# Projections issued as single products between small groups, all engines reordered, in a gated delta-rule kernel on eight cores

## The chip, the cores and the metric

One Trainium2 chip, all eight cores. Each core runs the same program on its own data; nothing is exchanged between them. The time is the device time of the slowest core, in microseconds (us), and the time before is the median of three runs.

## What is computed

Two sequences of 2048 tokens and width 512 go through half a feed-forward layer, an attention block with 16 heads of 128 by 128 and a state that is carried from token to token, and another half of the same feed-forward layer. The attention block, cut to what matters:

```python
q, k, v = (silu(conv4(x @ W.T)) for W in (Wq, Wk, Wv))      # 16 heads of 128
v_hat = einsum('bthk,vk->bthv', k, Wsv)                     # from |v_hat-v|, |.|_1, cosine:
beta, amp = sigmoid(mlp_b(s)), mlp_a(s)                     # two small networks per head and token
g = -exp(A_log) * softplus(k / |k| * amp + dt_bias)         # 128 decays per head and token
def step(S, inp):                                           # over all tokens
    S = S * exp(g_t)[..., None]
    delta = (v_t - einsum('bhk,bhkv->bhv', kn_t, S)) * b_t
    S = S + kn_t[..., None] * delta[..., None, :]
    return S, einsum('bhk,bhkv->bhv', qn_t * scale, S)
o = rms_norm(o) * norm_w * sigmoid(x @ Wg1.T @ Wg2.T + bg2)
return o @ Wo.T
```

All numbers are 32-bit floats.

## The kernel before

**Tiles and slots.** A core owns one tile of 512 tokens of one sequence and goes through the four tiles that end with its own, as the state must be carried to it. The work is 16 heads times 4 tiles, 64 pieces, and each passes through six stages: `project` (query, key and value projections, convolution, sums), `mix` (the two small networks, softplus, decays), `scores` (products of keys in seven levels), `inverse` (a triangular inverse in seven levels), `chunks` (the state, four chunks of 128 tokens in a row) and `finish` (gate and norm, own tile only). `LAG` delays each stage by one slot, so that slot j works on six pieces at once, and there are 69 slots. In one slot of four the piece in a given stage is the core's own tile; then `project` has the query too, `scores` doubles its products, `chunks` reads an output besides, and `finish` runs. Those extras lie in different slots, as the stages lag.

**Order.** Every engine has one loop over the slots in which the steps stand in an order written out by hand. An engine takes its steps strictly in that order, and a step waits on semaphores for the steps of others. `need(engine, signal, signal.at(j, n))` waits for the n-th event of slot j, `upto(j - 1)` for all events of the slots up to j - 1.

**TensorE.** A projection (`project`, L786) has four slices of 128 rows of the width; each 32-bit product counts as two instructions in the trace. So a slot has 16 instructions of L786 for key and value, and 24 where the query is wanted. Before, all of query and key stand in one row after `products(j, 0)`, and the value in two pairs of slices with `level_x(j, 2)` between them. The small groups are `products` (L910, one a level), `level_x` (L923, L950, L973) and `correct` (L936, L962, L984) of the inverse; the chain of a chunk is `read_state` (L1010), then `right_side` on VectorE (L1705), `solve` (L1023), `take_w` on ScalarE (L1362), `write_state` (L1036), `new_state` on VectorE (L1718). Transposes are `spread` (L868), `turn_v` (L879) and `turn_k` (L995); `predict` (L812) has eight products of 128 columns. `hidden` (L846) and `second_layer` (L857) are the small networks, with a Silu of ScalarE between them (`hidden_silu`, L1232), which loads a table first. `out_products` (L1064) form most of the last product by `Wo`, in seven pieces in each of the last four slots.

**VectorE** has the convolution taps (L1475), `scale_up` (L1662 and the rounding L1628, one a level), `invert` and `turn_inverse` (L1684, L1693), and small steps. **GpSimd** has `query_key` (L713), the placing of blocks (L679, L691), two steps of the softplus (L719, L726) and `longer_decays` (L740), which halves a tile of decays seven times. SyncE only issues the loads of weights.

**PSUM.** All 128 by 512 results go through two banks, `wide`. The table `WIDE` gives the order in which they take turns, and `claim` makes TensorE wait until the last but one has been read. The seven levels of scores lie in the banks `low` (levels 0 to 3 and 6) and `high` (4 and 5).

## Time and profile before

| | |
|---|---|
| median of 3 runs | 3112.68 us (3110.98 to 3138.23) |
| profiled execution | 3109.88 us |
| its span, slowest core (5) | 3108.2 us |
| spans of the eight cores | 3099.9 to 3108.2 us |
| busy share of the span: TensorE, VectorE, ScalarE, GpSimd | 82%, 61%, 50%, 19% |
| mean granted clock of TensorE on core 5 | 0.724 of 2.4 GHz |

The profile is of one execution and of its slowest core. TensorE's clock has two levels, 1.2 GHz (0.50 in a row) and 2.4 GHz (1.00); a number between them is a mean over a stretch. Busy time of TensorE is a union of modelled spans: back to back, the next product starts before the last one ends. A slot begins where VectorE has finished the step `features` of the one before.

### The profile page before, as it was taken

How to read it: one execution, taken by the hardware profiler on the slowest of the kernel's cores; microseconds unless marked ns; L12 is line 12 of the kernel's file. 1: busy time of each engine (PE TensorE's matmuls, PEld its weight loads, DVE VectorE, ACT ScalarE, POOL GpSimd, SP SyncE). 2: the span in 40 equal slices, each digit the busy share in tenths (PEclk: the TensorE clock that was granted, in tenths of full speed). 3: DMA queues.
4: the chain of work that ended last, by engine and by line, in shares of the span. 5: the costliest groups of instructions: out<-in, count | busy, mean ns of one | idle time of the engine just before them, and what ended most of it. 6: DMA issues, size and time to landing. Idle time of an engine off the chain costs nothing. (4 is left out here: it accounts for less than half of the span.)

```text
span 3108.2 us, 99748 instructions; the slowest of 8 cores (3099.9 to 3108.2 us)
## 1 busy us (share of the span) xinstructions
PE 2545.9 (82%) x40520; PEld 1771.2 (57%) x40520; DVE 1884.5 (61%) x5571; ACT 1556.7 (50%) x4887; POOL 595.8 (19%) x1155
## 2 busy tenths in 40 slices
PE   4868888878888888888888888888888888888788
PEld 2435565655666566566656655565656555655554
DVE  5556656665666666566666656566666656666652
ACT  2355545554655455455545545554555546554521
POOL 1012112221221122122112212221222112212210
PEclk9976676767767676766767677676767767676789
DMA  3000000000000000000000000000000000000100
GB/s 104 11 1 12 2 13 2 13 2 6 10 2 13 2 13 2 13 2 2 13 2 13 2 13 2 2 13 2 13 2 13 2 2 14 2 2 2 57 3 31
DMA packets 15886, 33.86 MB, mean 11 GB/s; under 512 B 2620, under 2 KB 5448, under 8 KB 15048
## 3 DMA queue, kind: packets, MB, share of 16 engines
q1 hardware_dynamic: 15144, 26.16, 2.6%
q8 instruction: 325, 5.32, 0.7%
q10 hardware_dynamic: 288, 1.31, 0.1%
q14 instruction: 129, 1.06, 0.1%
HBM read 25.11 MB, written 2.36 MB: 9 GB/s over the span
## 5 line engine op out<-in xcount | busy, mean ns | idle before, releaser
L786 PE MATMUL h_ps_wide<-yT,wqkv 128*128 128x512 f32 x1152 | 706.6, 763 | 4.1 <-PEq L86 4.1
L786 PEld LDWEIGHTS h_ps_wide<-yT,wqkv 128*128 128x128 f32 x1152 | 276.6, 257 | 288.7 <-issue 285.0
L679 POOL COPY full<-h_N 32x128 f32<-32x128 f32 x256 | 73.4, 287 | 1620.1 <-DVE h_N L1684 1612.1
L1705 DVE SCALAR_TENSOR_TENSOR h_rhs<-h_vT,h_beta,h_ps_chain 128x128 f32<-128x128 f32 x240 | 82.7, 345 | 354.9 <-PE h_ps_chain L1010 266.6
L1662 DVE TENSOR_TENSOR h_keys<-h_keys,h_decay_up 128x512 f32<-128x512 f32 x384 | 285.8, 744 | 11.3 <-PE h_ps_low L910 9.0
L1309 ACT COPY xl<-h_ps_bt 128x64 f32<-128x64 f32 x256 | 54.7, 214 | 473.1 <-PE h_ps_bt L923 464.1
L1628 DVE TENSOR_SCALAR h_keys<-h_keys 128x512 f32<-128x512 f32 (+2 forms) x640 | 279.0, 452 | 13.8
L910 PE MATMUL h_ps_low<-h_keys 128*32 128x16 f32 (+1 forms) x8704 | 216.8, 212 | 71.7 <-DVE h_keys L1628 59.2
L910 PEld LDWEIGHTS h_ps_low<-h_keys 128*32 128x32 f32 x8704 | 175.2, 135 | 112.5 <-DVE h_keys L1628 74.9
L1684 DVE COPY_PREDICATED h_N<-block_mask,h_ps_bt 128x64 f32<-128x64 uint32 x256 | 62.5, 244 | 252.4 <-PE h_ps_bt L936 248.5
L857 PE MATMUL h_ps_sums<-w,h_hT 128*128 128x4 f32 x256 | 57.5, 330 | 185.4 <-ACT h_hT L1232 182.1
L1010 PE MATMUL h_ps_chain<-h_S,h_keys 128*128 128x128 f32 x480 | 134.3, 370 | 91.5 <-DVE h_S L1718 91.3
L1362 ACT COPY h_w<-h_ps_chain 128x128 f32<-128x128 f32 x256 | 67.9, 265 | 260.0 <-PE h_ps_chain L1023 259.6
L1010 PEld LDWEIGHTS h_ps_chain<-h_S,h_keys 128*128 128x128 f32 x480 | 97.2, 240 | 139.3 <-DVE h_S L1718 107.1
L1023 PE MATMUL h_ps_chain<-h_rhs,full 128*128 128x128 f32 x512 | 169.2, 426 | 2.1 <-DVE h_rhs L1705 1.6
L1036 PE MATMUL h_ps_chain<-h_w,h_kT 128*128 128x128 f32 x512 | 167.4, 421 | 0.7 <-ACT h_w L1362 0.7
L857 PEld LDWEIGHTS h_ps_sums<-w,h_hT 128*128 128x128 f32 x256 | 52.4, 286 | 195.5 <-ACT h_hT L1232 137.7
L936 PE MATMUL h_ps_bt<-h_N,xl 32*32 32x16 f32 x8192 | 135.7, 196 | 21.5 <-ACT xl L1309 21.5
L1475 DVE SCALAR_TENSOR_TENSOR h_keys<-raw,conv_tab,h_keys 128x512 f32<-128x512 f32 x192 | 143.0, 745 | 16.0 <-ACT h_keys L1161 15.8
L1188 ACT ACTIVATE h_unread<-h_sq_e 128x128 f32<-128x128 f32 x512 | 151.5, 298 | 1.9
L1475 DVE SCALAR_TENSOR_TENSOR h_v<-raw,conv_tab,h_v 128x512 f32<-128x512 f32 x192 | 144.1, 751 | 13.4 <-ACT h_v L1161 10.9
L936 PEld LDWEIGHTS h_ps_bt<-h_N,xl 32*32 32x32 f32 x8192 | 109.5, 127 | 68.7 <-ACT xl L1309 30.2
(233 smaller groups left out, 5637.2 us busy)
## 6 DMA issues: line engine op xcount, KB each, us to landing
wqkv<-in_wq SPq DMA_DIRECT2D x16, 256.0 KB, 2.7
wqkv<-in_wk SPq DMA_DIRECT2D x16, 256.0 KB, 3.1
wqkv<-in_wv SPq DMA_DIRECT2D x16, 256.0 KB, 4.7
yT<-in_wo SPq DMA_DIRECT2D x1, 4096.0 KB, 15.1
f_x<-in_x SPq DMA_DIRECT2D x3, 1024.0 KB, 10.7
ffn_w<-in_ffn_w SPq DMA_DIRECT2D x1, 1024.0 KB
bwT_kept<-bwT SPq DMA_DIRECT2D x1, 1024.0 KB, 4.0
x<-in_x SPq DMA_DIRECT2D x1, 1024.0 KB, 15.5
```

The lines of the kernel that those rows point to most:

```text
L786: mm = pe.matmul(out[:, :], M["wqkv"][:, n % 2, x, t * P:(t + 1) * P], M["yT"][:, t, i * TT:(i + 1) * TT], start=(t == 0), stop=(t == sh.k ...
L857: mm = pe.matmul(PS["sums"][:, LOGITS.start + g * NU:LOGITS.start + (g + 1) * NU], M["hT"][:, g * P:(g + 1) * P], M["w2"][:, :], start=Tru ...
L910: mm = pe.matmul(to, plain(i)[:, u * P + left.start:u * P + left.stop], later, start=True, stop=True)
L936: mm = pe.matmul(flat(PS["bt"][left, 256 + 64 * (l - 1) + 16 * u:256 + 64 * (l - 1) + 16 * u + 16], l), M["xl"][right, 32 * u:32 * u + 32] ...
L1010: mm = pe.matmul(PS["chain"][:, 0:P], decayed("chunks", j)[:, u * P:(u + 1) * P], M["S"][:, u % 2, :], start=True, stop=True)
L1023: pe.matmul(PS["chain"][:, P:2 * P], full("chunks", j)[:, u, :], M["rhs"][:, u % 2, :], start=True, stop=True).then_inc(Sm["wps"], 1)
L1036: mm = pe.matmul(PS["chain"][:, 2 * P:3 * P], M["kT"][:, i % 2, u * P:(u + 1) * P], M["w"][:, u * P:(u + 1) * P], start=True, stop=True)
L1188: a = act.activation(M["unread"][:, u * P:(u + 1) * P], src[:, u * P:(u + 1) * P], func, accum_out=M["sum"][:, n, to.start + u:to.start + ...
L1475: dve.scalar_tensor_tensor(taps(i, x), raw_columns(i, x, t, TT), conv_weight(j, x, t), taps(i, x), ALU.mult, ALU.add).then_inc(Sm["conv_" ...
L1628: dve.tensor_scalar(x, x, GRID, GRID, ALU.add, ALU.subtract).then_inc(Sm[signal], 1)
L1662: dve.tensor_tensor(both, both, by, ALU.mult).then_inc(Sm["scaled"], 1)
L1705: dve.scalar_tensor_tensor(M["rhs"][:, u % 2, :], v, beta, PS["chain"][:, 0:P], ALU.mult, ALU.add).then_inc(Sm["rhs"], 1)
```

## The change

It computes the same, with the same instructions for the arithmetic. What differs is when each step stands in its engine's row.

- All loops run one slot more, and most steps of a slot j stand in pass j + 1. What used to be the end of slot j now lies in the next pass, among the first steps of the next piece.
- Each slice of a projection is a step of its own: the four of the value stand apart between chunk steps, small groups and `level_x5`; those of the key stand in three places (one, two, one); those of the query are spread over the end of one pass and the start of the next.
- `score_bank`: even levels lie in `low`, odd ones in `high`. `products` of a level waits for the pick two levels before.
- `WIDE` has another order, with a lateness for each name.
- On GpSimd, `query_key` stands between the second and third step of `longer_decays`, and the explicit waits for single signals become a wait for the newest instruction (`settled`).
- `out_products` all stand at the end of a pass.
- Some waits are added (`need` lines at the end of the diff). No DMA is added or moved, and the row of SyncE is unchanged.

The loops of before are in the listing above; here their new form is shown in full, the indentation shortened by 12 from GpSimd's part on. Lines of helpers on GpSimd in which `then_inc` only became `counted` are left out.

```diff
--- before.py
+++ after.py
@@ -344,8 +344,9 @@
         clear(nc, S.values())
 
 
-WIDE = (("qc", "project"), ("q", "project"), ("k", "project"), ("bc_a", "mix"), ("v", "project"), ("vT", "project"), ("vhat", "project"),
-        ("bc_c", "mix"), ("gate", "finish"), ("oT", "finish"), ("kT", "inverse"))
+WIDE = (("qc", "project", 0), ("gate", "finish", 1), ("vT", "project", 1), ("bc_a", "mix", 1), ("vhat", "project", 1),
+        ("v", "project", 0), ("bc_c", "mix", 1), ("kT", "inverse", 1), ("k", "project", 0), ("oT", "finish", 1),
+        ("q", "project", 0))
 XQ, XK, XV = range(3)
 NAMES = "qkv"
 
...
@@ -497,12 +498,13 @@
 
 
     where, last = {}, [None, None]
-    for j in range(slots):
-        for name, stage in WIDE:
-            if runs(stage, j) and (name not in ("qc", "q") or own(stage, j)):
+    for j in range(slots + max(late for _, _, late in WIDE)):
+        for name, stage, late in WIDE:
+            at = j - late
+            if runs(stage, at) and (name not in ("qc", "q") or own(stage, at)):
                 bank = len(where) % 2
-                where[j, name] = (bank, last[bank])
-                last[bank] = (j, name)
+                where[at, name] = (bank, last[bank])
+                last[bank] = (at, name)
 
...
@@ -596,7 +598,8 @@
 
     def score_bank(stage, j, l):
 
-        bank, first, width = ("low", 128 * l, 64) if l < NB - 1 else (("high", 0, 64), ("high", 128, 128), ("low", 0, 256))[l - NB + 1]
+        bank = ("low", "high")[l % 2]
+        first, width = (128 * (l // 2), 64) if l < NB else ((256, 128), (0, 256))[l - NB]
         out = PS[bank][:, first:first + 2 * width].rearrange("p (q m) -> p q m", q=2)
         return out if own(stage, j) else out[:, 1:2, :]
 
...
@@ -657,28 +660,38 @@
 
         @block.gpsimd
         def _(pool):
+newest, made = [], {}
+
+def counted(ins, name):
+    made[name] = made.get(name, 0) + 1
+    newest[:] = [name]
+    return ins.then_inc(Sm[name], 1)
+
+def settled():
+
+    if newest:
+        pool.wait_ge(Sm[newest[0]], made[newest[0]])
+
 def start_inverse(j):
 
     if not runs("inverse", j):
...
 def place_inverse(j):
 
     if not runs("inverse", j):
         return
     need(pool, inv, inv.at(j, NB))
-    need(pool, n_reset, n_reset.at(j, 1))
-    need(pool, sq_qk, sq_qk.upto(j))
     need(pool, wps, wps.upto(j - 1))
+    settled()
     for c in range(4):
         strip = slice(32 * c, 32 * c + 32)
         a = pool.tensor_copy(full("inverse", j)[strip, :, strip], by_chunk(block_inverse(j), 32)[strip, :, :])
-    a.then_inc(Sm["placed"], 1)
-    need(pool, placed, placed.at(j, 1))
+    counted(a, "placed")
+    settled()
 
 def place_turned(j):
     if not runs("inverse", j):
...
@@ -745,24 +759,24 @@
...
+for j in range(slots + 1):
     start_inverse(j)
+    soft_add(j - 1)
+    place_query_scores(j - 1)
+    longer_decays(j - 1, 0)
+    decayed_q(j - 1)
+    longer_decays(j - 1, 1)
     query_key(j)
+    longer_decays(j - 1, 2)
+    longer_decays(j - 1, 3)
+    longer_decays(j - 1, 4)
+    longer_decays(j - 1, 5)
+    longer_decays(j - 1, 6)
     place_inverse(j)
     place_turned(j)
     soft_rest(j)
...
@@ -1076,61 +1090,69 @@
...
+for j in range(slots + 1):
+    products(j - 1, 1)
+    correct(j - 1, 2)
+    project(j - 1, XQ, (1,))
+    turn_features(j - 1)
+    write_state(j - 1, 0)
+    project_q_carry(j)
+    project(j - 1, XQ, (2,))
+    project(j - 1, XQ, (3,))
+    hidden(j - 1)
+    gate_rows(j - 1)
+    read_state(j - 1, 1)
+    level_x(j - 1, 3)
+    turn_v(j - 1)
+    second_layer(j - 1)
+    correct(j - 1, 3)
+    products(j - 1, 2)
+    solve(j - 1, 1)
+    spread(j - 1, "bc_a", 1, amp, bc_a)
+    level_x(j - 1, 4)
+    write_state(j - 1, 1)
+    predict(j - 1)
+    products(j - 1, 3)
+    correct(j - 1, 4)
+    read_state(j - 1, 2)
+    project(j, XV, (0,))
+    solve(j - 1, 2)
+    level_x5(j - 1)
+    project(j, XV, (1,))
+    write_state(j - 1, 2)
+    products(j - 1, 4)
+    correct5(j - 1)
+    project(j, XV, (2,))
+    read_state(j - 1, 3)
+    products(j - 1, 5)
+    level_x6(j - 1)
+    project(j, XV, (3,))
+    spread(j - 1, "bc_c", 0, coef, bc_c)
+    solve(j - 1, 3)
+    correct6(j - 1)
+    products(j - 1, 6)
+    level_x(j, 1)
+    write_state(j - 1, 3)
+    turn_k(j - 1)
+    project(j, XK, (0,))
+    correct(j, 1)
+    token_sums(j - 1)
+    project(j, XK, (1,))
+    project(j, XK, (2,))
+    turn_o(j - 1)
+    read_state(j, 0)
     products(j, 0)
+    level_x(j, 2)
+    project(j, XQ, (0,))
+    project(j, XK, (3,))
     solve(j, 0)
+    out_products(j - 1, 0)
+    out_products(j - 1, 1)
+    out_products(j - 1, 2)
+    out_products(j - 1, 3)
+    out_products(j - 1, 4)
+    out_products(j - 1, 5)
+    out_products(j - 1, 6)
...
@@ -1406,51 +1430,51 @@
...
+for j in range(slots + 1):
+    take_raw(j - 1, XK)
+    take_w(j - 1, 0)
+    finish_root(j - 1)
+    take_features(j - 1)
+    silu_of(j - 1, XV)
+    take_raw(j - 1, XQ)
+    gate_tanh(j - 1)
+    hidden_silu(j - 1)
+    take_x(j - 1, 3)
+    take_v(j - 1)
     take_q_carry(j)
+    silu_of(j - 1, XK)
+    take_w(j - 1, 1)
+    square_values(j - 1)
+    take_x(j - 1, 4)
+    silu_of(j - 1, XQ)
+    exp_log_tables(j - 1)
+    beta_exp(j - 1)
+    square_q(j - 1)
+    soft_abs(j - 1)
+    take_w(j - 1, 2)
+    soft_exp(j - 1)
+    take_x5(j - 1)
+    square_k(j - 1)
+    soft_log(j - 1)
+    take_turned5(j - 1)
+    soft_relu(j - 1)
+    take_inverse5(j - 1)
+    take_level5(j - 1)
+    square_predictions(j - 1)
+    take_x6(j - 1)
+    take_raw(j, XV)
+    take_inverse6(j - 1)
+    take_w(j - 1, 3)
+    decays(j - 1)
+    normed(j - 1)
     take_x(j, 1)
+    error_magnitudes(j - 1)
+    o_squares(j - 1)
+    take_k(j - 1)
+    take_level6(j - 1)
+    square_errors(j - 1)
+    square_roots(j - 1)
     take_x(j, 2)
...
@@ -1771,67 +1801,67 @@
...
+for j in range(slots + 1):
+    turn_inverse(j - 1, 2)
+    new_state(j - 1, 0)
+    conv_tap(j - 1, XK, 1)
+    scale_up(j - 1, 1)
+    conv_tap(j - 1, XK, 2)
+    right_side(j - 1, 1)
+    finish_scale(j - 1)
+    conv_tap(j - 1, XQ, 0)
+    logits(j - 1)
+    conv_tap(j - 1, XQ, 1)
+    gate_norm(j - 1)
+    invert(j - 1, 3)
+    pick(j - 1, 1)
+    turn_inverse(j - 1, 3)
+    conv_tap(j - 1, XQ, 2)
+    scale_up(j - 1, 2)
+    new_state(j - 1, 1)
+    decay_logits(j - 1)
+    pick(j - 1, 2)
+    agreements(j - 1)
+    invert(j - 1, 4)
+    right_side(j - 1, 2)
+    turn_inverse(j - 1, 4)
+    pick(j - 1, 3)
+    scale_up(j - 1, 3)
+    coefficients(j - 1)
+    soft_delta(j - 1)
+    new_state(j - 1, 2)
+    scale_up(j - 1, 4)
+    errors(j - 1)
+    right_side(j - 1, 3)
+    pick(j - 1, 4)
+    scale_up(j - 1, 5)
     invert(j, 0)
+    softplus(j - 1)
     turn_inverse(j, 0)
+    scaled_keys(j - 1)
+    conv_tap(j, XV, 0)
+    scale_up(j - 1, 6)
+    pick_queries(j - 1, 5)
+    take_o(j - 1)
+    pick_queries(j - 1, 6)
+    decayed_keys(j - 1)
+    new_state(j - 1, 3)
+    conv_tap(j, XV, 1)
+    invert(j, 1)
+    rough_queries(j - 1)
+    finish_var(j)
+    rough_keys(j - 1)
+    take_sums(j - 1)
+    turn_inverse(j, 1)
+    conv_tap(j, XV, 2)
+    gated(j - 1)
+    right_side(j, 0)
     pick(j, 0)
     scale_up(j, 0)
+    features(j - 1)
+    invert(j, 2)
     conv_tap(j, XK, 0)
+    add_out(j - 1)
...
@@ -894,8 +908,8 @@
     else:
         need(pe, normal, normal.at(j, l))
         need(pe, normal_q, normal_q.at(j, l) if own("scores", j) else 0)
-    if l == NL - 1:
-        need(pe, picked, picked.at(j, NB - 1))
+    if l >= 2:
+        need(pe, picked, picked.at(j, l - 1))
     out = score_bank("scores", j, l)
     h = 1 << l
     per = 16 if l < NB else h
...
@@ -1200,6 +1222,7 @@
+    need(act, err, err.at(j, 1))
@@ -1253,6 +1276,7 @@
+    need(act, uln, uln.upto(j - 1))
@@ -1516,6 +1540,7 @@
+    need(dve, coef, coef.upto(j - 3))
@@ -1536,6 +1561,7 @@
+    need(dve, coef, coef.upto(j - 1))
@@ -1548,6 +1574,7 @@
+    need(dve, rhs, rhs.upto(j - 1))
@@ -1606,6 +1633,8 @@
+    else:
+        need(dve, picked, picked.at(j, l))
@@ -1696,6 +1725,7 @@
+    need(dve, coef, coef.upto(j - 3))
```

## Rows read from the trace of the kernel before

**Rows 1.** The page: busy us and share of each engine over the span.

```profile
PE 2545.9 (82%) x40520; PEld 1771.2 (57%) x40520; DVE 1884.5 (61%) x5571; ACT 1556.7 (50%) x4887; POOL 595.8 (19%) x1155
```

**Rows 2.** Four successive slots together, then each: window, length, busy us (PE PEld DVE ACT POOL), clock.

```profile
1065.00:1246.00 181.00, 151.99 (x2504) 108.24 (x2504) 111.44 (x336) 94.65 (x302) 36.77 (x70) 0.69 0.02 7
...
1065.00:1108.30 43.30, 35.72 (x634) 25.12 (x634) 26.61 (x80) 21.89 (x72) 8.03 (x14) 0.70 0.01 2
1108.30:1156.70 48.40, 43.11 (x693) 31.14 (x697) 27.92 (x84) 24.13 (x76) 10.56 (x19) 0.71 0.07 20
1156.70:1202.70 46.00, 37.47 (x626) 26.41 (x619) 28.61 (x86) 26.68 (x86) 9.95 (x17) 0.69 0.01 2
1202.70:1246.00 43.30, 35.70 (x569) 25.57 (x567) 28.31 (x88) 21.95 (x71) 8.23 (x20) 0.66 0.01 2
```

**Rows 3.** The projection products of L786 alone: the four slots, and the first.

```profile
1065.00:1246.00 181.00, 44.70 (x72) 17.60 (x72) 0.69 0.02 7
...
1065.00:1108.30 43.30, 10.86 (x16) 4.14 (x16) 0.70 0.01 2
```

**Rows 4.** Stretches of the first slot and of the next, columns as in 2.

```profile
1075.30:1078.10 2.80, 0.02 (x1) 0.02 (x1) 2.17 (x5) 2.70 (x4) 0.00 (x0) 1.00 0.00 0
...
1085.00:1092.00 7.00, 5.78 (x203) 3.72 (x202) 3.84 (x9) 3.02 (x7) 0.00 (x0) 0.98 0.01 2
1092.00:1098.60 6.60, 5.92 (x96) 5.06 (x96) 4.78 (x18) 5.53 (x17) 0.71 (x3) 0.50 0.01 2
1098.60:1102.00 3.40, 2.75 (x87) 2.06 (x83) 2.34 (x14) 3.32 (x16) 3.10 (x6) 1.00 0.05 12
1102.00:1109.00 7.00, 6.87 (x68) 5.79 (x68) 4.86 (x11) 6.25 (x25) 4.66 (x9) 0.50 0.00 0
1109.00:1115.60 6.60, 6.60 (x13) 3.44 (x13) 1.40 (x9) 0.32 (x2) 0.00 (x0) 0.50 0.01 2
```

**Rows 5.** Who waited for whom in these four slots: us in total, times, longest.

```profile
DVE h_rhs L1705 <- PE h_ps_chain L1010: 17.0, 5, 5.4
ACT h_fT L1225 <- PE h_ps_sums L838: 16.0, 4, 7.2
PE h_ps_sums L857 <- ACT h_hT L1232: 11.7, 4, 3.6
```

**Rows 6.** Line L786: duration in ns, first and last start, at either clock.

```profile
L786 PE MATMUL h_ps_wide<-yT,wqkv x5: 1061/1061/1061, 1110.9 to 1114.3; 128*128 128x512 f32 x5
L786 PE MATMUL h_ps_wide<-yT,wqkv x7: 593/593/593, 1116.7 to 1119.3; 128*128 128x512 f32 x7
```

**Rows 7.** TensorE in order of time in the first slot: start us, us, what.

```profile
1078.96 0.77 PE L1023 MATMUL h_ps_chain<-h_rhs,full 128*128 128x128 f32 x2
1079.66 0.62 PE L936 MATMUL h_ps_bt<-h_N,xl 32*32 32x16 f32 x32
1080.22 0.63 PE L910 MATMUL h_ps_low<-h_keys 128*32 128x16 f32 x32
...
1085.75 1.98 PE L786 MATMUL h_ps_wide<-yT,wqkv 128*128 128x512 f32 x4
1087.57 0.38 PE L1010 MATMUL h_ps_chain<-h_S,h_keys 128*128 128x128 f32 x2
...
1088.25 0.45 PE L910 MATMUL h_ps_low<-h_keys 128*32 128x16 f32 x32
1088.63 0.49 PE L1023 MATMUL h_ps_chain<-h_rhs,full 128*128 128x128 f32 x2
1089.05 0.44 PE L923 MATMUL h_ps_bt<-h_T,lower 32*32 32x16 f32 x32
...
1094.82 2.08 PE L812 MATMUL h_ps_wide<-wsv,h_keys 128*128 128x128 f32 x8
```

**Rows 8.** The last slots, between two additions of L1772, columns as in 2.

```profile
3010.07:3035.52 25.45, 23.04 (x368) 13.44 (x368) 5.99 (x20) 3.68 (x14) 1.72 (x6) 1.00 0.01 1
```

**Rows 9.** Waits of the whole span: one row for GpSimd.

```profile
POOL h_sq_qk L713 <- ACT h_q L1168: 458.4, 16, 29.1
```

186 lines of the change are left out of this document (12 added, 174 removed).

## The prediction

> **What bounds the kernel now.** I read the page first, then a table by stretches over four slots, then the same table for the projections, then stretches inside one slot, then the waits, then TensorE in order of time. The page gives TensorE 82% of the span and no other engine more than 61% [rows 1]. The table over four slots, one full turn of the tiles, shows how steady this is: in 181.0 us TensorE is busy 152.0, VectorE 111.4, ScalarE 94.7 [rows 2]. There are 16 turns, so they hold nearly all of the 3110 us. So TensorE sets the pace, and a slot costs its busy time plus its waits: 29.0 us of waits a turn, 7.3 a slot.
>
> Both parts have room. The busy time depends on the clock, which is 0.69 in these slots [rows 2], that is, at the low level about six tenths of the time. A projection product steps by 0.85 us at the low level (five starts from 1110.9 to 1114.3) and by 0.43 at the high one (seven starts from 1116.7 to 1119.3) [rows 6]. The 72 products of a turn take 44.7 us, 0.62 each [rows 3], so they run at a mixture. The waits have one shape: all engines stand for one another. While TensorE streams a row of projections, VectorE waits up to 5.4 us for `read_state` and ScalarE up to 7.2 us for the features; right afterwards TensorE waits 11.7 us in four times for the Silu between the small networks [rows 5], in one case 2.8 us with nothing at all (the stretch from 1075.3) [rows 4].
>
> **When the clock is high.** In one slot the clock is at 0.50 from 1102.0 to 1109.0 although TensorE is busy 6.87 of 7.0 us with small groups, chunk steps and transposes. It stays at 0.50 while projections run from 1109.0 to 1115.6, and only then is high. From 1085.0 to 1092.0 it is at 0.98 with TensorE busy only 5.78 of 7.0: there projection products stand among small groups and chunk steps, as the new order has them. It rises at 1098.6 without any projection, after `turn_v` and the eight products of `predict` [rows 4, 7]. I take from this that what brings the high level is many columns streamed through the full array, and not busy time. The Trainium skill says otherwise (TensorE: Matmul & The Clock Gate, "Why this matters for your kernels"): keep TensorE busy without long gaps and it stays at the full clock. By that rule the stretch at 1102 should have been fast, and the trace does not agree.
>
> **The change part by part, a slot without the own tile.**
>
> *TensorE's order.* Cut the new pass in two. The first part, from `products` 1 to `read_state` 2, holds no projection: 5 chunk steps, 8 small groups, two sets of four transposes, `predict` and the small networks. The second, from the first value slice to `solve` 0, holds all 16 projection products, 7 chunk steps, 9 small groups, three larger groups and two sets of transposes. Prices [rows 7]: start to start, a chunk step takes 0.70 at the low level (1078.96 to 1079.66) and 0.42 at the high one (1088.63 to 1089.05); a small group 0.56 (1079.66 to 1080.22) and 0.38 (1088.25 to 1088.63). High over low is 0.60 and 0.68; I take 0.63 for all that is no projection. `predict` took 2.08 at the low level; four transposes, half of it, 1.0; the small networks, eight products too with a turn of the features ahead, I put at 1.9.
>
> Now such a slot has 35.72 us busy, 10.86 of it projections [rows 2, 3], so 24.86 for the rest. The clock of 0.69 means the low level for 62% of the time; with 63% of that work done there, the rest would be 24.86 / (0.63 + 0.37 x 0.63) = 28.8 all low. The first part is 5 x 0.70 + 8 x 0.56 + 2.0 + 2.0 + 1.9 = 13.9 low. The second is 28.8 - 13.9 = 14.9 low, 9.4 high.
>
> Few full columns stand in the first part, so I leave it at the low level: 13.9. The second I take high: 9.4 + 16 x 0.43 = 16.3. Sum 30.2 instead of 35.7.
>
> *Switches.* Three rows of projection products become seven. What a switch between a full product and a small group costs is seen once: four products and the step to the chunk step took 1.82 us (1085.75 to 1087.57) where 4 x 0.43 = 1.72 [rows 7]. So 0.1 for each added row, 0.4 a slot, 1.6 a turn; bounds 0 and 0.15 x 2 x 4 = 1.2 a slot. The Trainium skill states that changing the tiling mode drains TensorE (TensorEngine Tiling (Array Packing), "Key Properties"), a rule that speaks against this change; the row above is the only measure of it here, and makes it small.
>
> *Per turn.* Projections: 72 x 0.43 = 31.0 instead of 44.7, -13.7. The rest: 23.3 instead of 24.86 in each slot, -6.4 (the extras of the own tile I leave as they are). Switches +1.6. As the level follows late, I let 15% of the second part stay low: low it would cost 14.9 + 13.7 = 28.6 instead of 16.3, so +1.8 a slot, +7.3. Sum for busy time -11.2.
>
> *Waits.* I placed one pass from the durations in the trace. TensorE nearly always had its next operand: the chunk steps stand 3 to 5 us apart, as long as their chain through VectorE and ScalarE takes; the Silu's table load lies behind `read_state`, `level_x` and `turn_v`; features are made while `solve` 0 and `products` 1 run. The weak places are where the next step comes just in time: `take_x` 2 behind `square_roots` on ScalarE, the raw value for the first tap, `decays` behind four copies. By hand about 1 us was left; the other end is today's 7.3. I take 4.5 a slot, as nothing in the trace has such ties: 18 instead of 29 a turn, -11.
>
> *VectorE and ScalarE* keep their instructions, 111.4 and 94.7 us a turn. At a turn of 159 us VectorE would be 70% busy, so it does not bound, but its row is where a delay spreads.
>
> *GpSimd.* `query_key` waits for the query's Silu, now 458 us in 16 times [rows 9], and five `longer_decays` stand behind it, for which `scale_up` 3 of the next pass waits. By hand they are ready just before. If they are late, it costs 1 to 5 us in one slot of four, 16 to 80 us in all; I take 0, with 80 in the range.
>
> *Added waits, banks.* `need` for `coef`, `rhs`, `uln`, `err` and `picked` ask for steps that are a slot old or stand earlier in the same row: 0. The alternating score banks let VectorE pick a level while TensorE writes the next; without them the late picks would stop TensorE. `claim` in the new order asks for a reader that by hand was 1 us or more early: 0. SyncE's row of loads does not move.
>
> *End.* `out_products` now stand in one block at the end of a pass. In the last slots they filled waits: TensorE was busy 23.0 of 25.5 us at the high clock [rows 8]. A block of 28 products is 12 us. Between 0 and 3 x 12 I take +10.
>
> **Sum.** -11.2 - 11 = -22.2 a turn, x 16 = -355, +10: -345. From the profiled execution's 3110 (span 3108, 2 around it; the median of the runs, 3113, is the same within 0.1%): 2765, which I give as 2770.
>
> **The rivals.**
>
> - *The clock stays high throughout.* `predict` and two sets of transposes in the first part, with shorter waits, might carry the level across. Then the first part is 8.8 instead of 13.9 (-20.6 a turn) and the 7.3 goes too: 130.9 a turn, of which VectorE is busy 111.4, about all it can be. 3110 - 16 x 50.1 + 10 = 2320. The rule of the Trainium skill above (TensorE: Matmul & The Clock Gate) would lead here. Against this rival: 1102 to 1109. With cases in between (below 2620): 0.12.
> - *The waits only move.* The clock gains, -11.2 x 16 + 10: 2940; if the waits grow by 11 a turn, no change. For it: six pieces are interlocked on five rows. From 2920 to below 3079: 0.15; within 1%: 0.05.
> - *The single products no longer raise the clock* (the slower side). For it: even a whole row of projections ran at 0.50 for almost 6 us from 1109 before the level rose [rows 4], and single products are thinner than a row. All low: 72 x 0.85 = 61.4, the rest 107.3 / 0.863 = 124.3, switches 1.6, waits perhaps 2 a slot: 195 a turn, 3110 + 16 x 14.3 + 10 = 3350. Each tenth of the second part at the low level costs 4.9 a turn, so it decides once some 60% of that part is low instead of 15%. Against it: 1085 to 1092. Chance of slower by over 1%: 0.08.
>
> **How the numbers follow.** The forecast has 0.60, and its own range is 2620 to 2920 (waits of 2 to 7 a slot, switches, GpSimd). The 8-in-10 range takes in part of the two neighbours: 2560 to 3020. A difference under 1% is about what cannot be told from none. Faster 0.60 + 0.12 + 0.15 = 0.87, same 0.05, slower 0.08.
>
> **What would show it.** Turns of 155 to 162 us; the mean step of L786 at 0.43 to 0.50; the clock high where value and key slices stand and low around `predict`, its mean about 0.77; waits of TensorE at 4 to 5 us a slot, with those of L857 for the Silu and of L1705 for `read_state` mostly gone; VectorE at 70%. The prediction is wrong if the clock is low in the second part, if TensorE's waits are still 7 us a slot, or if `scale_up` waits for `longer_decays`.

## The result and the profile after

The kernel after takes 2307.45 us, the median of 4 runs from 2303.90 to 2320.47, against 3112.29: a ratio of 0.740, with a 95% interval of 0.736 to 0.745. That is 26% less time, below the range that was given (2560 to 3020), and within 1% of the first rival's figure, 2320 us.

The page of the profiled execution (slowest core, span 2318.8 us), the lines that answer to [rows 1] and the clock in 40 slices:

```profile
PE 2080.0 (90%) x40520; PEld 1456.0 (63%) x40520; DVE 1899.4 (82%) x5571; ACT 1521.0 (66%) x4873; POOL 673.0 (29%) x1155
...
PEclk8877888788989988898989899998989898987579
```

The numbers of instructions of TensorE and VectorE are those of before. VectorE's busy time is nearly the same (1884.5 before, 1899.4 now), and TensorE's is 466 us lower: it ran the same work at a higher clock.

A turn, four slots, is read best from ten of them. The table by stretches goes from one run of the step `square_roots` on ScalarE (L1382 before, L1406 after, one a slot) to the one forty slots later; first the kernel before, core 5 (length, busy us of PE, PEld, DVE, ACT, POOL, clock, DMA share, GB/s):

```profile
796.60:2588.50 1791.90, 1499.41 (x25041) 1067.04 (x25040) 1114.18 (x3351) 945.82 (x3000) 367.39 (x701) 0.70 0.02 7
```

The kernel after, core 3: the same ten turns, then one turn and its four slots, to set beside [rows 2]:

```profile
636.60:1889.40 1252.80, 1148.52 (x25041) 829.47 (x25041) 1123.53 (x3352) 920.98 (x2991) 414.86 (x700) 0.91 0.03 10
1793.40:1916.20 122.80, 112.47 (x2499) 81.00 (x2503) 111.84 (x336) 91.94 (x299) 41.48 (x71) 0.93 0.03 11
1793.40:1828.10 34.70, 28.92 (x550) 20.77 (x554) 31.06 (x93) 21.59 (x70) 12.18 (x21) 0.85 0.01 2
1828.10:1857.60 29.50, 27.79 (x611) 21.01 (x608) 25.68 (x77) 21.72 (x71) 6.65 (x11) 0.88 0.01 3
1857.60:1889.40 31.80, 30.55 (x751) 21.49 (x751) 29.17 (x91) 25.53 (x84) 11.59 (x22) 1.00 0.09 30
1889.40:1916.20 26.80, 25.22 (x602) 17.73 (x604) 25.93 (x78) 23.10 (x76) 11.06 (x17) 1.00 0.02 6
```

A turn fell from 179.2 to 125.3 us. TensorE's busy part of it fell from 149.9 to 114.9 (-35.0), its waits, length less busy, from 29.3 to 10.4 (-18.9), or 2.6 a slot. The clock rose from 0.70 to 0.91: at its low level for 60% of the time before, for 18% now. VectorE is busy 112.4 of 125.3, 90%. The two ends add up with it: from the first to the last `square_roots` (63 slots) the span shrinks from 2792.2 to 1968.7 us, what lies ahead grows by 18 and what lies behind by 16; -789 together, and the profiled executions differ by 3109.9 - 2320.5 = 789.

The prediction cut the pass in two. Here is the first part, from `products` 1 to `read_state` 2, in the four slots of this turn, same columns, and then two stretches at the low level:

```profile
1794.62:1808.07 13.45, 11.47 (x293) 9.83 (x293) 11.28 (x45) 8.71 (x23) 0.00 (x0) 0.75 0.01 2
1829.80:1842.58 12.78, 12.06 (x302) 10.72 (x301) 9.50 (x38) 9.06 (x24) 0.00 (x0) 0.73 0.01 3
1860.29:1872.00 11.71, 11.71 (x308) 8.94 (x307) 9.91 (x33) 9.89 (x26) 1.35 (x2) 1.00 0.22 76
1890.18:1900.11 9.93, 9.50 (x297) 7.55 (x295) 9.44 (x40) 8.84 (x25) 0.00 (x0) 1.00 0.04 10
...
1800.10:1806.90 6.80, 6.80 (x120) 6.20 (x118) 4.96 (x16) 4.86 (x17) 0.00 (x0) 0.50 0.01 2
...
2120.90:2202.90 82.00, 71.70 (x1424) 57.37 (x1424) 55.03 (x161) 32.37 (x105) 22.89 (x44) 0.50 0.05 18
```

From 1800.10 TensorE is busy without any gap and stands at 0.50. The four first parts do not hold the same work. The first two have nothing of the own tile, and no product of 512 columns. In the third stand three slices of the query (6 instructions of 128x512), in the fourth the product of the gate, `gate_rows` (L1061, 2 such instructions). Over all ten turns of this core the mean clock of the first part was 0.69, 0.73, 1.00 and 0.94 in these four kinds of slot, and it was busy 12.1, 12.1, 11.7 and 10.1 us; the second part was busy 18.8, 16.8, 16.8 and 16.4 us at 0.87, 1.00, 1.00 and 1.00. In the last slots, where no projection runs any more, the clock is low for 82 us at a stretch.

The kernel after also shows a third level, 0.81, which the trace of the kernel before does not have. The same stretch on core 3 and on core 5 (each line is of one core):

```profile
330.00:390.00 60.00, 59.76 (x1212) 41.71 (x1212) 50.84 (x160) 45.33 (x149) 14.85 (x31) 0.81 0.05 17
...
330.00:390.00 60.00, 56.69 (x1339) 39.42 (x1328) 56.78 (x171) 49.24 (x161) 23.27 (x39) 1.00 0.06 18
```

On cores 2 and 3 the level of 0.81 stands where others have 1.00 from 67 to 488 us, on cores 0 and 1 from 1821 to 2243 us, on cores 4 to 7 never. So the ten turns of core 3, from 636.60 on, are free of it.

TensorE in order of time in the first part of the last of these slots, without the gate's product (start us, us, engine, line, what), to read beside [rows 7]:

```profile
1894.60 0.66 PE L893 MATMUL h_ps_wide<-ident,h_v 128*128 128x128 f32 x4
...
1896.13 0.44 PE L924 MATMUL h_ps_low<-h_keys 128*32 128x16 f32 x32
1896.50 0.49 PE L1037 MATMUL h_ps_chain<-h_rhs,full 128*128 128x128 f32 x2
1896.83 0.60 PE L882 MATMUL h_ps_wide<-ident,h_coef 128*128 128x128 f32 x4
...
1898.05 1.06 PE L826 MATMUL h_ps_wide<-wsv,h_keys 128*128 128x128 f32 x8
1899.04 0.45 PE L924 MATMUL h_ps_high<-h_keys 128*32 128x16 f32 x32
1899.41 0.44 PE L950 MATMUL h_ps_bt<-h_N,xl 32*32 32x16 f32 x32
...
1900.11 1.02 PE L800 MATMUL h_ps_wide<-yT,wqkv 128*128 128x512 f32 x2
1900.97 0.38 PE L1037 MATMUL h_ps_chain<-h_rhs,full 128*128 128x128 f32 x2
```

The chunk step and the small group follow each other at 0.33 to 0.37 us, against 0.38 to 0.42 taken for the high level; `predict` (L826) takes 1.0, the 2.08 of before halved. A projection product steps by 0.43 (two from 1900.11 to 1900.97).

The waits in this turn (engine, tile and line, who released it, total us, times, longest), to set beside [rows 5], and GpSimd's row of the whole span, beside [rows 9]:

```profile
ACT h_w L1386 <- PE h_ps_chain L1037: 8.5, 7, 2.2
PEld h_ps_high L924 <- DVE h_keys L1657: 7.8, 6, 3.3
PE h_ps_high L924 <- DVE h_keys L1657: 6.6, 5, 3.1
ACT h_fT L1248 <- PE h_ps_sums L852: 3.6, 4, 1.8
```

```profile
POOL h_sq_qk L727 <- ACT h_q L1190: 266.6, 16, 19.3
```

The 11.7 us of TensorE for the Silu and the 17.0 of VectorE for `read_state` are gone; ScalarE's 16.0 for the features are 3.6. Of TensorE's 10.3 us in this turn, 6.6 are now for VectorE's rounding of the scaled keys (L1657) ahead of a score group.

### The profile page after: what moved, and what is told of

Its sections match the earlier page's. It is cut to its first block and busy times, and to the rows that moved or that the text cites. A ratio compares the mean times of both kernels' runs of the same rounds, so it can differ in the third digit from the quotient of the medians.

```text
span 2318.8 us, 100437 instructions; the slowest of 8 cores (2287.1 to 2318.8 us)
## 1 busy us (share of the span) xinstructions
PE 2080.0 (90%) x40520; PEld 1456.0 (63%) x40520; DVE 1899.4 (82%) x5571; ACT 1521.0 (66%) x4873; POOL 673.0 (29%) x1155
## 5 line engine op out<-in xcount | busy, mean ns | idle before, releaser
L800 PE MATMUL h_ps_wide<-yT,wqkv 128*128 128x512 f32 x1152 | 640.0, 655 | 4.8 <-PEq L86 4.1
L1657 DVE TENSOR_SCALAR h_keys<-h_keys 128x512 f32<-128x512 f32 (+2 forms) x640 | 316.7, 511 | 11.6
L800 PEld LDWEIGHTS h_ps_wide<-yT,wqkv 128*128 128x128 f32 x1152 | 191.2, 199 | 78.6 <-issue 64.6
L924 PE MATMUL h_ps_high<-h_keys 128*32 128x16 f32 (+1 forms) x5120 | 97.0, 199 | 99.4 <-DVE h_keys L1657 85.3
L924 PE MATMUL h_ps_low<-h_keys 128*32 128x16 f32 (+1 forms) x6656 | 148.1, 201 | 28.1 <-issue 15.2
L733 POOL TENSOR_TENSOR h_del<-h_u,h_del 128x512 f32<-128x512 f32 x64 | 92.8, 1451 | 241.9 <-DVE h_del L1609 240.7
L924 PEld LDWEIGHTS h_ps_high<-h_keys 128*32 128x32 f32 x5120 | 75.9, 118 | 134.5 <-DVE h_keys L1657 105.2
L1037 PEld LDWEIGHTS h_ps_chain<-h_rhs,full 128*128 128x128 f32 x512 | 98.5, 222 | 73.6 <-issue 36.3
L1748 DVE SCALAR_TENSOR_TENSOR h_S<-h_S,h_chunk_decay,h_ps_chain 128x128 f32<-128x128 f32 x240 | 80.7, 336 | 70.8 <-PE h_ps_chain L1050 58.3
L754 POOL TENSOR_TENSOR h_decay_up<-h_decay_up 128x128 f32<-128x128 f32 (+4 forms) x320 | 131.1, 410 | 22.6
L1182 ACT COPY raw<-h_ps_wide 128x512 f32<-128x512 f32 x128 | 75.1, 587 | 94.6 <-PE h_ps_wide L800 93.6
## 6 DMA issues: line engine op xcount, KB each, us to landing
x<-in_x SPq DMA_DIRECT2D x1, 1024.0 KB, 16.8
```

The source lines that it names most:

```text
L733: counted(pool.tensor_tensor(M["del"][:, :], M["u"][:, :], M["del"][:, :], ALU.subtract), "ucor")
L754: counted(pool.tensor_tensor(block_decay(i, l + 1), two[:, :, 0], two[:, :, 1], ALU.mult), "pyramid")
L800: mm = pe.matmul(out[:, :], M["wqkv"][:, n % 2, x, t * P:(t + 1) * P], M["yT"][:, t, i * TT:(i + 1) * TT], start=(t == 0), stop=(t == sh.k ...
L924: mm = pe.matmul(to, plain(i)[:, u * P + left.start:u * P + left.stop], later, start=True, stop=True)
L1037: pe.matmul(PS["chain"][:, P:2 * P], full("chunks", j)[:, u, :], M["rhs"][:, u % 2, :], start=True, stop=True).then_inc(Sm["wps"], 1)
L1657: dve.tensor_scalar(x, x, GRID, GRID, ALU.add, ALU.subtract).then_inc(Sm[signal], 1)
```

## The experiments

The questions: is it the clock, and does it follow the columns streamed or the busy time; what is each part of the change worth; and is VectorE a bound by now. Unless the text says "the kernel before", the kernel after was edited. Per-turn numbers are those of ten turns, as above, on the slowest core of the profiled execution unless another is named. Percentages against the kernel after compare the medians.

**Spreading undone in the new order.** The four value slices and the four key slices each in one block, all else as in the kernel after:

```diff
-                project(j, XV, (0,))
...
-                project(j, XV, (3,))
+                project(j, XV)
```

> The changed kernel with one thing undone: the four slices of the value stand in one row where the third stood, those of the key in one row where the second stood; all else as in the changed kernel. Theory A (the spread slices are what keeps the clock up): the columns of a slot fall into two heaps, the clock falls between them from 0.88 to 0.80 or less, TensorE's busy time rises from 112 to 125 us a turn or more, and the time from 2307 to 2450 us or more. Theory B (the order of all engines against each other, by the waits it takes away, brings the gain, and the clock follows from the denser row): the clock stays at 0.86 or more and the time within 3% of 2307 us.

Measured: 2448.69 us, ratio to before 0.786 (0.773 to 0.799), 6.1% above the kernel after. Ten turns (core 6):

```profile
640.40:1994.90 1354.50, 1226.53 (x25042) 884.09 (x25042) 1115.26 (x3350) 921.60 (x2991) 407.73 (x700) 0.85 0.03 9
```

A turn is 135.4 us; TensorE is busy 122.7 (+7.8) and waits 12.8 (+2.4). This core was at 0.81 for 6% of these turns; cores 0 to 5, which were not, have turns of 131.6 to 135.0 us, at the low level for 23 to 28% of them. So the single products are worth 7 to 10 us a turn, most of it busy time that goes with the clock: in time (2449 us) what theory A asks for, with a clock of 0.85 instead of its 0.80 or less. The new order without them keeps 82% of the gain.

**Spreading alone in the old order.** TensorE's order of before with the same slices set out singly:

```diff
-                project(j, XK)
+                project(j, XK, (0,))
...
+                project(j, XK, (3,))
```

> The kernel before with one thing done alone: the slices of key and value stand singly between small groups in TensorE's row (key between the steps of the small networks and of the first levels, value between level_x 2 and products 3); the other engines keep their rows. Theory A (spread slices alone keep the clock up): clock from 0.72 to 0.80 or more, time from 3112 to 2900 us or less. Theory B (the engines' rows against each other matter): VectorE and ScalarE still wait for the same results, the clock stays below 0.76 and the time within 4% of 3112 us.

Measured: 3309.95 us, ratio 1.061 (1.052 to 1.069). Ten turns:

```profile
837.20:2746.20 1909.00, 1524.13 (x25063) 1033.57 (x25055) 1122.59 (x3351) 939.29 (x3000) 366.02 (x698) 0.70 0.02 7
```

A turn is 190.9 us. The clock stays at 0.70, as theory B had it, but the time rises by more than its 4%: the waits grow from 29.3 to 38.5. ScalarE's wait for the raw projections, 127.5 us over the span before, is now 369.9.

```profile
ACT raw L1165 <- PE h_ps_wide L786: 369.9, 128, 9.9
```

The spreading goes with a higher clock only in the new order (0.85 without it, 0.91 with it). By itself it delays the readers of the projections, and costs 6%.

**Work taken away from TensorE.** The three later slices of each projection stream 128 of their 512 columns; this work is left out, so these times are of less work:

```diff
+                    cols = TT if t == 0 else P
-                    mm = pe.matmul(out[:, :], M["wqkv"][:, n % 2, x, t * P:(t + 1) * P], M["yT"][:, t, i * TT:(i + 1) * TT],
+                    mm = pe.matmul(out[:, 0:cols], M["wqkv"][:, n % 2, x, t * P:(t + 1) * P], M["yT"][:, t, i * TT:i * TT + cols],
```

> The changed kernel with work left out: of each projection's four slices the first streams all 512 columns, the other three only 128, so 6 of 10 projection columns are gone; the number of instructions, all waits and all other work stay. At the high clock that is 4 us less of TensorE a slot. Theory A (the clock is high because of the columns that stream through the full array): the clock falls from 0.88 to 0.75 or less, the other groups run at the low level, and the time does not fall below 2307 us, it may rise. Theory C (the clock is high because TensorE hardly waits): clock 0.86 or more; as VectorE is busy 91% of a turn, the time falls by only some per cent, to about 2200.

Measured: 2495.16 us, ratio 0.801 (0.795 to 0.808): 8.1% *slower* than the kernel after, which does all of the work. Ten turns:

```profile
646.80:2039.70 1392.90, 1247.70 (x25082) 1007.81 (x25085) 1129.45 (x3351) 927.54 (x2990) 391.36 (x700) 0.69 0.03 9
```

TensorE's clock is 0.69 instead of 0.91, and its busy time rises from 114.9 to 124.8 a turn although more than half of the projections' columns are not streamed. It is busy 90% of these turns, hardly less than the 92% of the kernel after. So the level does not follow the busy share. This is theory A.

The same edit on the kernel before, to see the order at one and the same clock:

> The kernel before with the same work left out as in c_part: three of four slices of each projection stream 128 columns instead of 512. Beside c_part (2495 us, clock 0.71) it gives what the order of the engines is worth where the clock is low in both. Theory A+ (the order takes away waits, 5 us a slot, and besides brings the columns close enough together for the high clock; both count): clock below 0.65, time 2850 to 3050 us, so the order alone is worth 12 to 18% at a low clock. Theory K (nearly all of the gain is the clock, the order by itself brings little): 2500 to 2700 us, within 8% of c_part.

Measured: 2860.86 us, ratio 0.916 (0.907 to 0.924).

```profile
727.70:2364.10 1636.40, 1308.35 (x25029) 1036.99 (x25033) 1115.83 (x3352) 944.31 (x3000) 369.15 (x702) 0.68 0.03 8
```

Between the two (clock 0.68 and 0.69) the new order takes a turn from 163.6 to 139.3 us, of which 18.3 are waits (32.8 to 14.5) and 6.1 busy time; 12.8% in the median. The time is where theory A+ put it; its clock, below 0.65, was not reached. So with the clock low in both, the waits fall by nearly as much as they did in the change (-18.9). Of the other 35.0 us of the change's -53.9 a turn, 6.1 come here without a higher clock; some 29 are left for the clock. The same edit also shows a limit of counting columns: it took the clock of the new order from 0.91 to 0.69, but that of the old one only from 0.70 to 0.68.

**Columns taken from `predict` alone.** 32 of its 128 columns are streamed, the rest left out:

```diff
-                    mm = pe.matmul(out[:, u * P:(u + 1) * P], plain(i)[:, u * P:(u + 1) * P], M["wsv"][:, :], start=True, stop=True)
+                    mm = pe.matmul(out[:, u * P:u * P + 32], plain(i)[:, u * P:(u + 1) * P], M["wsv"][:, 0:32], start=True, stop=True)
```

> The changed kernel with work left out: the eight products of predict stream 32 columns each instead of 128; all else stays. They stand in the first part of a pass, which holds no projection and which the prediction left at the low level. At the high clock this is 0.6 us less of TensorE a slot. Theory A1 (the first part is high because of its own full columns, predict's above all, once its steps stand close together): the clock of a turn falls from 0.91 to 0.86 or less and the time does not fall. Theory A2 (the projections of the second part carry the level over the first): clock 0.90 or more, time down by up to 1.5%.

Measured: 2336.17 us, ratio 0.750 (0.747 to 0.753), 1.2% slower than the kernel after, with less work again.

```profile
634.50:1891.60 1257.10, 1187.78 (x25106) 853.28 (x25106) 1109.62 (x3352) 921.36 (x2991) 399.87 (x700) 0.87 0.03 10
```

TensorE is busy 118.8 us a turn (+3.9) at a clock of 0.87 instead of 0.91, and the waits took in nearly all of it (125.7 against 125.3). These are the turns of core 4, 10% of them at 0.81. Cores 0 to 3 never were at 0.81: their turns are 124.0 to 126.6 us, busy 116.8 to 118.6, at the low level for 22 to 25%, where cores 4 to 7 of the kernel after have 124.5 to 125.7, busy 114.4 to 115.6, and 17 to 20%. So the columns of `predict` alone change the clock a little, between the two theories; the 1.2% in the median is in part the level of 0.81, and what is clear is only that less work did not save time.

**Work added to the kernel before.** Four full products, eight instructions of 128 columns each, ahead of `predict`, `turn_v`, `turn_k` and the spreading of one coefficient, written to where the next step writes anyway:

```diff
+            def filler(out):
+                for u in range(NU):
+                    pe.matmul(out[:, u * P:(u + 1) * P], M["ident"][:, :], M["wsv"][:, :], start=True, stop=True)
```

> The kernel before with more work and nothing else: ahead of predict, turn_v, turn_k and the second spread TensorE streams four full products (8 instructions of 128 columns) of constants into the bank it has just claimed; they are overwritten. That is 32 instructions a slot, 3.5 us at the high level and 6.8 at the low one. Theory A (columns bring the clock up, and the low clock is what costs): clock from 0.72 to 0.85 or more, and the time does not rise, or falls: by 0 to 8%. Theory C (the clock follows TensorE's busy time or the waits, or is worth little): the clock stays within 0.04 of 0.72 and the time rises by 220 to 430 us.

Measured: 3190.57 us (3187.25 and 3193.89) against 3114.98 for the kernel before on the same chip, 2.4% more. The cores differ: 3097.6 us at a clock of 0.824 on core 3, 3185.5 at 0.761 on core 7. The busy line and the ten turns of core 3, then those of core 7:

```profile
PE 2546.3 (82%) x42568; PEld 1842.7 (59%) x42568; DVE 1881.4 (61%) x5571; ACT 1561.0 (50%) x4887; POOL 592.3 (19%) x1155
...
810.20:2580.30 1770.10, 1476.20 (x26332) 1092.43 (x26322) 1113.32 (x3351) 948.22 (x3000) 364.32 (x700) 0.83 0.02 7
```

```profile
812.00:2642.60 1830.60, 1565.99 (x26334) 1161.30 (x26323) 1110.57 (x3350) 950.36 (x3001) 362.39 (x699) 0.75 0.02 7
```

On core 3 TensorE issues 2048 instructions more than before and is busy 2546.3 us, as much as core 5 in [rows 1]; its turn is 177.0 us, where core 3 had 178.4 before. The clock records of all eight cores say more. Before, they stand at the low level for 59 to 60% of the ten turns; with the added products for 29 to 34%, on every core. What sets the cores apart is the level of 0.81: cores 0 and 1 spent 60 and 61% of these turns there, cores 4 to 7 43 to 48%, cores 2 and 3 4 and 5%. One stretch on core 0 and on core 3:

```profile
1024.00:1039.00 15.00, 13.76 (x226) 11.18 (x225) 10.65 (x28) 12.02 (x45) 9.94 (x17) 0.81 0.01 2
...
1024.00:1039.00 15.00, 9.88 (x140) 6.29 (x139) 12.31 (x32) 10.32 (x25) 5.08 (x9) 1.00 0.01 2
```

So the added columns took off nearly half of the time at the low level without a single step moved, and where the 0.81 level hardly came (turns of 177.0 and 177.7 us) they paid for themselves; with it a turn is 181.2 to 183.1 us. The mean clock, 0.754 to 0.824, missed the 0.85 of theory A, and the 76 us missed the 220 to 430 of theory C. As a tuning it is no gain, as the slowest core sets the time. With the two runs of less work it speaks for columns and against the busy share: that is 83% of the turns of core 3 here and 84% before, at clocks of 0.83 and 0.70.

**Each level waits for the pick just before it.** What one bank for all levels would enforce; the banks themselves stay:

```diff
-                if l >= 2:
-                    need(pe, picked, picked.at(j, l - 1))
+                if l >= 1:
+                    need(pe, picked, picked.at(j, min(l, NB)))
```

> The changed kernel with one wait undone to what one bank for neighbouring levels would ask for: products of a level wait for the pick of the level just before, not of the one two before. VectorE makes these picks late in its row (pick 1 behind invert 3, pick 2 behind decay_logits). If the alternation of banks carries a part of the gain: TensorE waits at products 2 to 4, a turn grows by 4 us or more and the time by 3% or more. If not: within 1% of 2307 us.

Measured: 2532.49 us, ratio 0.813 (0.809 to 0.817), 9.8% above the kernel after. Ten turns, and two rows of its waits that the kernel after has not at all:

```profile
658.90:2065.40 1406.50, 1231.19 (x25033) 895.98 (x25032) 1127.46 (x3352) 922.59 (x2992) 401.37 (x700) 0.84 0.03 9
```

```profile
PE h_ps_high L924 <- DVE lower L1641: 151.8, 72, 4.2
...
PE h_ps_low L924 <- DVE lower L1641: 56.0, 64, 1.2
```

These waits are 208 us in 64 slots, 13 a turn, as expected if the alternation carries a part; a turn's waits grow by 7.1 (10.4 to 17.5) and its busy time by 8.2 (114.9 to 123.1), as the clock falls from 0.91 to 0.84. The waits cost, and as the clock falls with them they cost again.

**A lighter VectorE.** Rounding of the scaled keys for one column of each run only, the rest left out:

```diff
-                on_grid(both, "normal")
+                on_grid(both[:, :, :, 0:1] if l < 6 else both, "normal")
```

> The changed kernel with work left out: the rounding of the keys after each level but the last takes one column of each run instead of all, with the same number of instructions and the same waits, which takes most of 20 us off VectorE's 112 us a turn for the upper levels. Theory V (VectorE, busy 91% of a turn, now sets the pace): the time falls from 2307 by 5% or more. Theory P (TensorE, busy 92%, still sets it, VectorE only where scores are the core's own): it falls by 1 to 3%.

Measured: 2260.66 us, ratio 0.724 (0.717 to 0.730). The edit took only 3.7 us of VectorE's 112.4 a turn, since short runs are not cheap; so it was done again with one of the blocks, in whole runs (`both[:, :, 0:1, :]`):

> The changed kernel with work left out: the rounding of the keys after each level but the last takes one block of each half instead of all, the same instructions and waits; e_light left VectorE with 108.7 of 112.4 us a turn, as a stepped write saved little, so this one repeats the question with a size that counts: by the durations of L1657 it should take 8 to 12 us a turn. Theory V (VectorE sets the pace): the turn shortens by about as much, time 2307 to 2150. Theory P (TensorE, busy 115 of 125, sets it): the turn cannot go below 115 and shortens by 3 to 5 us, time 2230 to 2260.

Measured: 2248.58 us, ratio 0.722 (0.720 to 0.723), 2.5% below the kernel after.

```profile
604.90:1820.80 1215.90, 1137.19 (x25107) 822.38 (x25106) 1067.57 (x3352) 921.98 (x2991) 410.47 (x700) 0.92 0.03 10
```

VectorE is busy 106.8 us a turn (-5.6), and the turn falls by 3.7 to 121.6, two thirds of that; 16 x 3.7 = 59 us, and the medians differ by 59. TensorE's waits fall from 10.4 to 7.9. Both lighter runs came out as theory P had it: TensorE still sets the pace, and a part of its waits is for this rounding. But VectorE is close behind, idle for 3 us of a slot (125.3 less 112.4, over four), where it was idle for 17 before (179.2 less 111.4).

**GpSimd's order.** `query_key` behind all `longer_decays` instead of ahead of some:

```diff
-                query_key(j)
...
+                query_key(j)
```

> The changed kernel with one thing undone: GpSimd's query_key stands after all steps of longer_decays instead of between the second and the third. In one slot of four it no longer holds five of them up. If the new place costs something (16 to 80 us, as the range of the prediction allowed), the time falls by that; if the decays are ready in time, as placed by hand, it stays within 1% of 2307 us.

Measured: 2305.51 us, ratio 0.738 (0.730 to 0.746), within 0.1% of the kernel after. The two executions, 2294.00 and 2317.02, lie 1% apart, so a cost of 16 us or less could hide here; 80 us could not.

**The end.** The pieces of `out_products` set out between the steps of the pass instead of in one block behind it, much as before the change:

```diff
+                out_products(j - 1, 0)
...
-                out_products(j - 1, 0)
-                out_products(j - 1, 1)
```

> The changed kernel with one thing undone: the seven pieces of out_products stand apart in TensorE's row again instead of in one block at the end of a pass. The profile of the changed kernel has 178 us from the last feature step to the end, the one before 161, with the clock at its low level for 82 us from 2121. If the block and the missing filling cost that: 10 to 20 us less than 2307. If the end is bound by the chain of chunks whatever stands between: within 5 us.

Measured: 2286.46 us, ratio 0.732 (0.725 to 0.738). From the last `square_roots` to the end it takes 162.7 us; the kernel after took 177.8, the one before 161.4. Its ten turns are those of the kernel after (125.5 us a turn). Together with GpSimd's order:

> The changed kernel with the pieces of out_products apart again (h_tail) and query_key after all longer_decays (f_pool). If the two add up: 2280 to 2290 us, about 1% faster than the changed kernel, from the last slots alone; if the second costs time in the turns, above h_tail's 2286.

Measured: 2283.09 us, ratio 0.733 (0.731 to 0.735). That is 1.1% below the kernel after, and its interval lies below that of the kernel after (0.736 to 0.745). It cannot be told from the run with the pieces set out alone (0.732), so GpSimd's order adds nothing that shows.

## Why the prediction was wrong, step by step

**What bounds the kernel, and the model of a turn: held.** TensorE sets the pace and a turn is its busy time plus its waits. 16 turns at -53.9 are -862, of which -824 were found between the first and the last `square_roots`: that stretch is 63 slots (-849), and the first turns were slower by 25 us. There the clock of core 3 was 0.83 and 0.82 from 200 to 637 us, with the level of 0.81 in it; core 5, without that level, had 0.88 and 0.92. The two ends take back 34.

**The first part of the pass: this step failed.** The prediction took a slot without the own tile, left its first part at the low level because few full columns stand in it, 13.9 us, and applied that to all four slots of a turn; "the extras of the own tile I leave as they are". For the two slots that are such slots this was not far off: the first part was low for 63 and 53% of its time and busy 12.1 us, between the 13.9 of the forecast and the 8.8 of the rival. In the other two the own tile puts full products of 512 columns into the first part, the query's slices or the gate's product, and it went by at 1.00 and 0.94: busy 11.7 and 10.1 us, or 9.2 in both without these products (6 and 2 instructions at 0.43). That is 4.7 less than priced in each, 1.8 in each of the others, 13 a turn. It is about half of what the busy time was missed by: -35.0 instead of -11.2 a turn. The other half lies in the second part and in the extras, which were left at the old mixture of levels. The term for a level that follows late, 7.3, was too large as well: the second part was low in one slot of four, 5.6 of 76.0 us in a turn, 7% instead of 15%.

What was missed is in the text of the prediction itself. It held that the level comes from columns streamed, and then priced all four slots of a turn by the one kind that has the fewest of them. And the stretch that it set against the rival, 1102 to 1109 [rows 4], is mostly the work of `level_x6`, `correct6`, `products` 6 and `turn_k`, which in the new order stands in the second part, between projection products, and not in the first. A shorter wait counts too, as the run with waits for the picks shows from the other side. Order, waits and clock hang together, and the sum treated them as separate terms.

**The waits: right mechanism, size too small.** Taken at 4.5 a slot (18 a turn), found at 2.6 (10.4), between that and the 1 us of the placement by hand. The waits that were named are gone. The pair of runs at nearly one clock shows the order alone giving -18.3, so this gain did not need the clock. What is left is VectorE's rounding, which the prediction named only as a place where delays spread.

**Projections and switches.** The group of L800 alone is busy 38.80 us a turn, not 31.0:

```profile
1793.40:1916.20 122.80, 38.80 (x72) 11.30 (x72) 0.93 0.03 11
```

Part of that is the low stretches, and part is how the row counts: a product lasts 592 ns where the next may start after 430, so every row of products has an overlap of 0.16 us with the group behind it, and there are more rows now. From the starts, the step is 0.43 as taken. Two products and the step to the next group took 0.96 or 0.97 us in five cases between 1889 and 1912 (one is 1910.99 to 1911.95) and 0.86 in one (1900.11 to 1900.97), against 2 x 0.43: a switch of 0.1, as taken, or 0. One thing in its reading was wrong. The step from 1085.75 to 1087.57 [rows 7], with which the prediction measured a switch to a small group, leads to a chunk step, and both are products on the full array (128*128 in the rows), so no mode changes there. The step at 1911.95 does lead to a group on 32*32 tiles, and costs the same 0.1:

```profile
1910.99 1.02 PE L800 MATMUL h_ps_wide<-yT,wqkv 128*128 128x512 f32 x2
1911.95 0.44 PE L950 MATMUL h_ps_bt<-h_N,xl 32*32 32x16 f32 x32
```

The rule on draining at a mode change (the Trainium skill, TensorEngine Tiling (Array Packing), "Key Properties") did not show as a cost beyond that.

**The zeros.** VectorE's and ScalarE's work is unchanged, as said. GpSimd at 0: no cost of its place could be seen. The added waits: none of their rows stands among the first in the turn's waits. The banks stood at 0 as well, with the remark that without them late picks would stop TensorE. The run with the wait gives the remark a size: 9.8%, some 225 us, the largest of the single parts that were undone. That is the price of late picks with one bank for neighbouring levels, not a gain over the kernel before, in whose order no such waits are seen. VectorE at 90% instead of 70% follows from the shorter turn; 5.6 us off its turn were then worth 2.5%.

**The end.** +10 taken, +16 found, and taken back by the run with the pieces set out (-15). The 18 us at the other end were not foreseen. Most of them go with the level of 0.81: up to the first `square_roots` cores 2 and 3, which had it from 67 us on, took 168.9 and 172.3 us, while the other six, without it at that time, took 152.9 to 159.3, against 151.2 to 156.1 on the cores of the kernel before.

**The rivals.** The first came true in size: a turn is 125.3 us against its 130.9, the difference being shorter waits. In mechanism it is right for two slots of a turn and not for the other two, whose first part is still at the low level for over half of its time; over all slots the clock is high for 82% of the time. That the total agrees within 1% is in part luck: the shorter turns, -61 us against its sum, were set off by the slower first turns and the two ends, +49. It had a chance of 0.12, and the weight against it was one stretch that does not stand in the first part. Of the third, slower one, the run with spreading alone is the nearest case: single products among the old order, clock 0.70 and not lower, 6% slower through waits. The fall of the clock on which it rested did not appear.

**The rule of the Trainium skill** (TensorE: Matmul & The Clock Gate, "Why this matters for your kernels"), kept busy without long gaps it stays at the full clock, led near the right number here. The runs do not bear out its reason: TensorE was at 0.50 with 6.80 of 6.80 us busy, and at 90% and 92% busy the clock was 0.69 with fewer columns and 0.91 with all of them.

**Open.** The runs tell columns from the busy share, but not which columns hold the level in which slot. A product of 512 columns in the first part is not enough by itself: in the run with fewer columns in the projections the gate's product stands there as before, and that first part was at the low level for 84 to 91% of its time on the eight cores, instead of 13% on core 3 of the kernel after (the one with the query's slices, thinned too, for 26 to 43% instead of 0; the two plain ones for 72 to 77%). So what runs ahead of it counts as well. Why the same cut of columns moved the clock of the old order so little is open. So is what brings the level of 0.81. Where it comes, cores 0 and 1, 2 and 3, 4 and 5, or 6 and 7 enter it together (in the kernel after two of these pairs, at different times), while other cores with the same work do not have it.

## What to carry to other kernels

Where TensorE's clock is not high throughout, price an order by how evenly it spreads the products that stream many columns, and price every kind of slot by what stands in it and ahead of it, not one kind for all: here two of four first parts were fast and two were not. Price the all-high case in full even if one stretch speaks against it, and check in which place that stretch will stand. In the one run that added waits, a net 7 us of them a turn cost 15. Less work on TensorE can be slower, and a spreading of products that others wait for did not pay without moving those others too. After such a gain look for the next bound at once; here VectorE went from 62% to 90% of a turn without a change in its work. And read the clock of every core: a mean of 0.75 on one and 0.83 on another was here the same relief from the low level, with a third level, 0.81, on top.

## What was unexpected about the hardware

Taking away more than half of the projections' columns made the kernel 8.1% slower (2495 us against 2307), at a granted clock of 0.69 instead of 0.91 in the ten turns.

Adding 2048 instructions to the kernel before took nearly half of the time at the low level off on every core, from 59 or 60% of ten turns to 29 to 34%. On core 3 TensorE's busy time stayed where the slowest core had it before (2546.3 us against 2545.9).

With the products added, cores that do the same work went at mean clocks from 0.754 to 0.824 and took times up to 88 us apart. Their clock records show why: six of the eight were at 0.81 for 43 to 61% of the ten turns, the other two for 4 and 5%. No core of the kernel before ever stood at 0.81.
